# The end of a perceiver layer done by pairs of batches, the first pair beside the attention steps

**Profile.** How to read it: one execution, slowest core, us unless ns; L and a number is a source line. 1 busy time by engine, 2 the same in 40 slices (tenths; PEclk the granted TensorE clock), 3 DMA queues, 4 the chain that set the end, 5 groups by cost and what they waited for, 6 DMA issues and landing times.

```text
span 708.3 us, 20616 instructions
## 1 busy us (share of the span) xinstructions
PE 621.4 (88%) x8641; PEld 412.0 (58%) x8643; DVE 493.3 (70%) x723; ACT 466.0 (66%) x933; POOL 170.3 (24%) x210
## 2 busy tenths in 40 slices
PE   5988999989989997978688677899999989958997
PEld 3356567556556564655465455666666656635665
DVE  5757798878898524466866778879899999233432
ACT  3756787976886884655764635698797898921221
POOL 3263700800700813404401401070160000000000
PEclk9999999999999996699799988999999999987999
DMA  4646773427465550000000002434433233000000
GB/s 113 189 138 239 202 263 131 121 48 271 138 226 160 181 167 0 2 1 0 1 1 1 0 1 45 150 101 142 129 122 103 84 100 107 3 1 1 0 1 15
DMA packets 33238, 65.48 MB, mean 92 GB/s; under 512 B 11610, under 2 KB 19972, under 8 KB 31732
## 3 DMA queue, kind: packets, MB, share of 16 engines
q1 hardware_dynamic: 33148, 64.18, 29.4%
HBM read 42.18 MB, written 21.25 MB: 90 GB/s over the span
## 4 chain that ended last, share of the span: by engine, by line
PE 55%; DVE 22%; ACT 12%; issue 6%; POOL 1%; DMA 1%; SPq 1%; POOLq 0%; DVEq 0%; ACTq 0%
DVE max_part L2243 12%; PE ps L1924 11%; PE ps L1903 6%; ACT probs L2106 6%; PE ps L1845 5%; PE ps L1823 4%; PE ps L1811 4%; PE ps L907 2%; PE ps L908 2%; PE ps L914 2%; PE ps L737 2%; PE ps L689 2%; ACT q_both L2045 1%; PE ps L789 1%; PE ps L807 1%
## 5 line engine op out<-in xcount | busy, mean ns | idle before, releaser
L2243 DVE TENSOR_REDUCE max_part<-ps 128x2 f32<-128x1024 f32 x256 | 301.8, 1218 | 46.4 <-PE ps L1845 45.4
L2106 ACT ACTIVATE probs<-ps 128x512 f32<-128x512 f32 x512 | 275.7, 596 | 76.4 <-PE ps L1903 72.9
L1924 PE MATMUL ps<-probs,vones 128*9 128x128 f32 x4096 | 165.3, 278 | 5.0 <-issue 3.0
L1845 PE MATMUL ps<-kstack,q_both 52*128 52x512 bf16 x512 | 156.9, 392 | 14.1 <-DVE max_part L2243 9.3
L1903 PE MATMUL ps<-q_both,kstack 52*128 52x128 bf16 x2048 | 159.4, 220 | 2.0 <-issue 2.0
L1924 PEld LDWEIGHTS ps<-probs,vones 128*9 128x9 f32 x4096 | 89.6, 90 | 51.7 <-ACT probs L2106 27.3
L1903 PEld LDWEIGHTS ps<-q_both,kstack 52*128 52x128 bf16 x2048 | 109.0, 95 | 11.0 <-issue 7.0
L1845 PEld LDWEIGHTS ps<-kstack,q_both 52*128 52x128 bf16 x512 | 46.6, 94 | 72.8 <-issue 38.7
L2366 POOL CAST k_part<-k_rest 128x512 bf16<-128x512 f32 x28 | 17.2, 613 | 182.1 <-ACT k_rest L2085 181.1
L1823 PE MATMUL ps<-wx_v,ctxT 128*128 128x128 f32 x256 | 37.9, 292 | 5.4 <-DVE vones L2217 2.1
L1823 PEld LDWEIGHTS ps<-wx_v,ctxT 128*128 128x128 f32 x256 | 31.7, 195 | 10.2 <-DVE vones L2217 2.5
(11 more groups left out here) (264 smaller groups left out, 834.9 us busy)
## 6 DMA issues: line engine op xcount, KB each, us to landing
kstack<-k_twice SPq DMA_DIRECT2D x124, 128.0 KB, 2.7
k_twice<-k_part SPq DMA_DIRECT2D x16, 512.0 KB, 5.9
k_once<-k_part SPq DMA_DIRECT2D x16, 512.0 KB, 6.9
kstack<-k_once SPq DMA_DIRECT2D x124, 64.0 KB, 2.6
ctx_dram<-ctxT SPq DMA_DIRECT2D x4, 1024.0 KB, 5.4
ctxT<-ctx_dram SPq DMA_DIRECT2D x4, 1024.0 KB, 7.2
ctx_in<-in_ctx SPq DMA_DIRECT2D x3, 1024.0 KB, 5.7
ctx_in<-in_ctx SPq DMA_DIRECT2D x4, 256.0 KB, 3.9
```

The lines of the kernel that those rows point to most:

```text
L1845: last = pe.matmul(ps[:, BANK_OF["X", n, m][e], :], q_max[head_rows(e, ROWS), p, n % B, :], kstack[head_rows(e, ROWS), n % 2, p, c * BANK: ...
L1924: last = pe.matmul(ps[32 * i:32 * i + VW, ACC, j * P:(j + 1) * P], vones[:, n % 2, t, 4 * j + i, :], probs[:, s % SLOTS, e, 2 * u + p, :], ...
L2106: act.activation(probs[:, s % SLOTS, e, :, :], ps[:, bank_of(("E", s, e)), :].rearrange("p (t q) -> p t q", t=4), ACT.Exp, scale=HD ** -0. ...
L2243: dve.tensor_reduce(max_part[:, m // CHUNKS % 2, m % CHUNKS, :], ps[:, lo:lo + 2, :], AX.X, ALU.max)\
```

**Starting point.**

- median of 3 runs: 705.22 us (703.72 to 707.21)
- profiled execution: time, span: 710.14 us, 708.3 us
- busy over the span: TensorE, VectorE, ScalarE: 88%, 70%, 66%
- chain that ended last, shares: TensorE, VectorE, ScalarE, issue: 55%, 22%, 12%, 6%
- granted TensorE clock, mean of the span: 0.947

**Reference program.**

```python
x = x + xattn(ctx, ctx, layernorm(x), mask)          # ends with: out @ Wo + bo
# spins, on h = layernorm(x), per batch
s = h @ W_spin.T + b_spin
scores = (s @ W_J.T) @ s.T / sqrt(128)
field = softmax(scores) @ s
x = x + tanh(beta * (s + mean(s) @ W_global.T + field))
# experts, on h = layernorm(x)
logits = h @ gate_w                                   # 8 experts
xs = h * sigmoid(max(logits))
y_e = (silu(xs @ rt_gate_e) * (xs @ rt_up_e)) @ rt_down_e
x = x + swiglu_shared(h) + y_[argmax(logits)]
```

**Change tried.** The end goes by two pairs of batches, in operations 256 columns wide. The first pair's output projection, spins and routing up to the rows of expert 0 are put beside steps of batches 6 and 7. After the last step, three fixed tables (one each for TensorE, ScalarE, VectorE) set the order: the first pair's 18 units with the second pair's chain between them, then the second pair's 18 units. Each of TensorE's words names the bank it writes. The `keep_clock` matmuls of the end are gone. The tiles of the end lie in `ctx_in` and `ctxT`. The down products of both pairs gather in bank 0; one addition and one store of all four batches end the kernel as before. The matmul, SiLU and product of a unit are the same operations on half the columns, done 36 times instead of 18.

```diff
-KEEP = {"start": 2, "middle": 4, "spins": 8, "experts": 26}
+KEEP = {"start": 2, "middle": 4}
 BESIDE = {
     "PE": { ...
+           (6, 9): "p_turn:00", (6, 11): "p_out:00", (6, 16): "s_turn:00", (6, 18): "s_spin:00", (6, 19): "s_token:00",
+           (6, 21): "s_pair:00", (6, 24): "s_scores:00", (6, 31): "s_turn_p:00", (7, 2): "s_field:00", (7, 10): "m_turn:00",
+           (7, 12): "m_logits:00", (7, 18): "m_turn_xs:00", (7, 20): "e_mask:00"},
     "ACT": { ...
+            (6, 9): "p_rows:00", (6, 16): "s_rows:00", (6, 18): "s_spinT:00", (6, 21): "s_pairT:00", (6, 25): "s_exp:00",
+            (6, 31): "s_probsT:00", (7, 4): "s_tanh:00", (7, 10): "m_rows:00", (7, 14): "m_tanh:00", (7, 18): "m_xs_rows:00"},
     "DVE": { ...
+            (6, 11): "p_add:00", (6, 12): "s_stats:00", (6, 14): "s_apply:00", (6, 19): "s_tok:00", (6, 20): "s_mean:00",
+            (6, 24): "s_max:00", (6, 28): "s_prob:00", (7, 2): "s_sum:00", (7, 6): "m_stats:00", (7, 8): "m_apply:00",
+            (7, 12): "m_best:00", (7, 13): "m_route:00", (7, 16): "m_scaled:00", (7, 20): "e_rows:00"},
 }
+POOL_END = "s_rstd:00 m_rstd:00 s_rstd:01 m_rstd:01"
+END_PE = """
+    e_up:00@1 e_up:01@2 e_up:02@3 p_turn:01@5 e_down:00@0 p_out:01@6 e_mask:01@4 e_down:01@0 e_up:03@1 e_down:02@0
+    e_up:04@2 s_turn:01@7 e_mask:02@4 e_down:03@0 s_spin:01@5 s_token:01@6 s_pair:01@7 e_up:05@3 s_scores:01@5 e_down:04@0
+    e_up:06@1 e_mask:03@4 e_down:05@0 e_up:07@2 e_up:08@3 s_turn_p:01@7 e_mask:04@4 s_field:01@6 e_down:06@0 e_down:07@0
+    e_up:09@1 e_down:08@0 e_up:010@2 e_mask:05@4 e_up:011@3 e_down:09@0 m_turn:01@5 e_up:012@1 m_logits:01@7 e_down:010@0
+    e_mask:06@4 e_down:011@0 e_up:013@2 e_down:012@0 m_turn_xs:01@6 e_up:014@3 e_mask:07@4 e_up:015@1 e_mask:10@4
...
+    e_down:117@0
+"""
+END_ACT = """
+    e_silu:00 e_silu:01 p_rows:01 e_silu:02 e_silu:03 e_silu:04 s_rows:01 s_spinT:01 s_pairT:01 e_silu:05 s_exp:01
+    e_silu:06 s_probsT:01 e_silu:07 e_silu:08 s_tanh:01 e_silu:09 e_silu:010 e_silu:011 m_rows:01 e_silu:012 m_tanh:01
+    m_xs_rows:01 e_silu:013 e_silu:014 e_silu:015 e_silu:016 e_silu:017 e_silu:10 e_silu:11 e_silu:12 e_silu:13 e_silu:14
...
+END_DVE = """
+    e_act:00 e_act:01 e_act:02 p_add:01 s_stats:01 e_rows:01 s_apply:01 e_act:03 e_act:04 e_rows:02 s_mean:01 s_tok:01
+    s_max:01 e_act:05 e_rows:03 s_prob:01 e_act:06 e_rows:04 e_act:07 e_act:08 s_sum:01 m_stats:01 e_rows:05 e_act:09
+    m_apply:01 e_act:010 e_act:011 m_best:01 m_route:01 e_act:012 e_rows:06 m_scaled:01 e_rows:07 e_act:013 e_act:014
...
-        scratch_at = [HALF]
-        s_T = carve(B, P)
...
+        end_space = [ctx_in[:, :, :].rearrange("p t d -> p (t d)"), ctxT[:, 0, :], ctxT[:, 1, :]]
+        s_T, s_tok, s_eT, s_probs, s_probsT, s_meanrows, m_xs, m_xsT = [
+            space[:, B * P * i:B * P * (i + 1)].rearrange("p (b n) -> p b n", b=B) for space in end_space[0:2] for i in range(4)]
+        halves = [end_space[2][:, 2 * P * i:2 * P * (i + 1)] for i in range(8)]
+        m_xe, m_silu, m_act = halves[0:2], halves[2:5], halves[5:8]
+            def s_scores(l, g):
+                bank = free("s_scores", l, g)
+                pe.wait_ge(*done("s_pairT", l, g))
+                for b in pair(g):
+                    last = pe.matmul(ps[:, bank, b % 2 * P:(b % 2 + 1) * P], s_eT[:, b, :], s_T[:, b, :], start=True, stop=True)
+                last.then_inc(signal("s_scores", l, g), 1)
+            def e_up(g, k):
+                bank = free("e_up", g, k)
+                e = unit_expert(k)
+                pe.wait_ge(*(done("e_rows", g, e) if e < E else done("m_rows", 0, g)))
+                gate, up, _ = unit_weights(k)
+                src = m_xe[e % 2] if e < E else flat(xnT[:, both(g), :])
+                pe.matmul(ps[:, bank, 0:2 * P], gate, src, start=True, stop=True)
+                pe.matmul(ps[:, bank, 2 * P:4 * P], up, src, start=True, stop=True).then_inc(signal("e_up", g, k), 1)
+            def e_down(g, k):
+                pe.wait_ge(*done("e_act", g, k))
+                for b in pair(g):
+                    last = pe.matmul(ps[:, 0, b * P:(b + 1) * P], m_act[k % 3][:, b % 2 * P:(b % 2 + 1) * P], unit_weights(k)[2],
+                                     start=(g == 0 and k == 0 and b == 0), stop=(k == MU - 1 and b % 2 == 1), skip_group_check=True)
+                last.then_inc(signal("e_down", g, k), 1)
+            def end():
+                pe.wait_ge(sem("max_taken"), 2 * STEPS * B)
+                pe.wait_ge(sem("e_taken"), 4 * STEPS * B)
+                pe.wait_ge(*done("m_xs_rows", 0, 0))
+                pe.wait_ge(*done("e_rows", 0, 0))
+                pe.wait_ge(sem("w_e"), loads["w_e"])
+                for kind, l, i in END["PE"]:
+                    work[kind](l, i)
+            def s_exp(l, g):
+                act.wait_ge(*done("s_max", l, g))
+                for b in pair(g):
+                    last = act.activation(s_probs[:, b, :], ps[:, MID_BANK["s_scores", l, g], b % 2 * P:(b % 2 + 1) * P], ACT.Exp,
+                                          bias=s_bias[:, b:b + 1], scale=D ** -0.5, accum_out=s_den[:, b:b + 1])
+                last.then_inc(signal("s_exp", l, g), 1)
+            def e_silu(g, k):
+                act.wait_ge(*done("e_up", g, k))
+                if unit_before(g, k, 3):
+                    act.wait_ge(*done("e_act", *unit_before(g, k, 3)))
+                act.activation(m_silu[k % 3], ps[:, MID_BANK["e_up", g, k], 0:2 * P], ACT.Silu).then_inc(signal("e_silu", g, k), 1)
+            def e_act(g, k):
+                dve.wait_ge(*done("e_silu", g, k))
+                if unit_before(g, k, 3):
+                    dve.wait_ge(*done("e_down", *unit_before(g, k, 3)))
+                dve.tensor_tensor(m_act[k % 3], m_silu[k % 3], ps[:, MID_BANK["e_up", g, k], 2 * P:4 * P], ALU.mult)\
+                   .then_inc(signal("e_act", g, k), 1)
-        def pe_middle1(pe, transposes, keep_clock):
...
             cross_attention(1)
-            pe_middle1(pe, transposes, keep_clock)
+            end()
```

More of the change, by code:

```diff
@@ L217, in in_order @@
     if engine == "POOL":
-        return pieces_of(f"{POOL_FIRST} {POOL_NEXT} {MIDDLE_POOL} {POOL_LAST} {POOL_AFTER}")
-    first, last = [[p for n in batches for k in range(STEPS) for p in beside(engine, n, k)] for batches in ((B - 2, B - 1), (B,))]
-    return first + MIDDLE[engine] + last
+        return pieces_of(f"{POOL_FIRST} {POOL_NEXT} {MIDDLE_POOL} {POOL_LAST} {POOL_AFTER} {POOL_END}")
+    first, last = [[p for n in batches for k in range(STEPS) for p in beside(engine, n, k)]
+                   for batches in ((B - 2, B - 1), range(B, 2 * B))]
+    return first + MIDDLE[engine] + last + END[engine]
 def middle_counts():
@@ L243, in middle_counts, with middle_banks @@
     return counts
-def middle_banks():
-    banks, before, owner = {}, {}, {ACC: ("o_weigh", 0, 1)}
-    for word, piece in zip(MIDDLE_PE.split(), MIDDLE["PE"]):
+def middle_banks(table, owner):
+    banks, before = {}, {}
+    for word, piece in zip(table.split(), pieces_of(table)):
         first = int(word.split("@")[1])
@@ L253, in middle_banks @@
         banks[piece] = first
-        before[piece] = sorted({owner[b] for b in own if b in owner})
+        before[piece] = [] if piece[0] == "e_down" else sorted({owner[b] for b in own if b in owner})
         for b in own:
@@ L361, in sem @@
             return sems[name]
-        NORMS = ("xattn0", "s1", "m1")
+        NORMS = ("xattn0",)
         def nth(signal, tag):
@@ L563, in perceiver, with unit_before @@
         MU = 2 * E + 2
+        def unit_before(g, k, count):
+            at = MU * g + k - count
+            return (at // MU, at % MU) if at >= 0 else None
         def unit_expert(k):
@@ L837, in pe_middle0, with p_turn, p_out @@
                     "c_stack": c_stack, "c_max": c_max, "c_row": c_row}
+            def p_turn(l, g):
+                bank = free("p_turn", l, g)
+                pe.wait_ge(sem("attended"), B + 2 * (g + 1))
+                turn(attn_tok, g, bank).then_inc(signal("p_turn", l, g), 1)
+            def p_out(l, g):
+                bank = free("p_out", l, g)
+                pe.wait_ge(*done("p_rows", l, g))
+                pe.wait_ge(sem("w_o1"), loads["w_o1"])
+                for b in pair(g):
+                    last = pe.matmul(ps[:, bank, b % 2 * P:(b % 2 + 1) * P], xnT[:, b, :], wx[1]["o"][:, :], start=True, stop=True)
+                last.then_inc(signal("p_out", l, g), 1)
@@ new lines, in s_turn, with s_spin @@
+            def s_turn(l, g):
+                bank = free("s_turn", l, g)
+                pe.wait_ge(*done("s_apply", l, g))
+                turn(xn, g, bank).then_inc(signal("s_turn", l, g), 1)
+            def s_spin(l, g):
+                bank = free("s_spin", l, g)
+                pe.wait_ge(*done("s_rows", l, g))
+                pe.wait_ge(sem("w_later"), loads["w_later"])
+                pe.matmul(ps[:, bank, 0:2 * P], wspin[:, :], flat(xnT[:, both(g), :]), start=True, stop=True)\
```

(209 more changed lines are left out.)

154 lines of the change are left out of this document (21 added, 133 removed), and 6 rows, old and new, of the table BESIDE.

**Effect.** Change in run time: -2.6%.

| | before | after |
|---|---|---|
| median | 705.08 us (4 runs) | 687.05 us (4 runs, 684.67 to 688.88) |
| ratio | | 0.974 (95% interval 0.9698 to 0.9781) |
| profiled execution: time, span | 710.14, 708.3 us | 684.67, 682.9 us |
| busy: TensorE, VectorE, ScalarE | 88%, 70%, 66% | 89%, 73%, 69% |
| granted TensorE clock, mean of the span | 0.947 | 0.970 |

The kernel became 18.0 us faster by the medians. Ratios with an interval are of fast runs alone (a run over 1.5% above the fastest of its kernel counts as slow), so they can differ a little from the quotient of two medians. The two profiled spans differ by 25.4 us, which is more than the medians do, so the traces are compared between marks. At step 2 of each batch, and after the last step, ScalarE copies the sums of the batch before (`sums`).

A forecast was written before the change was run, and what follows sets the result against it. VectorE was to set the pace in batches 6 and 7 (7 us more), TensorE's work plus 8 us of stall the end (65 us instead of 86): 14 us less, 691 us, range 683 to 699.

The forecast's parts named there:

- the end shrinks by 21 us: After the last step: the end, 86 us before the store, takes 65 us.
- Two terms of the sum: Steps of batches 6 and 7 take 7 us more; the end takes 65 us instead of 86.
- The steps: forecast 7 us: Batches 6 and 7: half the chain adds 7 us on VectorE, which sets the pace, so the last step ends 7 us later.
- The end: forecast 65 us: After the last step: 57 us if nothing stalls, plus 8 us of stall, against 86 us before.
- 55 us of TensorE work: After the last step: TensorE has 50 us of experts and about 5 us of the second chain.
- 2 us of start: After the last step: 2 us of start, counted in the 57 us without stalls.
- 8 us of stall: In the end: the second chain's 32 to 34 us outlasts 24 us of other work beside it, leaving 8 us.
- a second chain of 32 to 34 us: Beside the first pair's experts: narrower, at full clock, but hops queue behind expert units; 32 to 34 us against 40 before.
- 24 us of work beside it: In the end: 24 us of other work laid beside the second chain.
- some six more: ScalarE in the end: changes between SiLU and exp or tanh, 1.28 us each, some six times more than before.
- The other side: In the end: every second-chain hop holds up TensorE, 40 us exposed, end nearly 85 us, about 712 us; slower 0.04.

**Why the prediction was right.**

The forecast was 691 us with a range of 683 to 699; the kernel took 687.05. It said that half of the chain goes beside the attention steps of batches 6 and 7, where it costs 7 us, and the other half beside the first pair's experts, so that the end shrinks by 21 us. The mechanism was as forecast. Two terms of the sum were off: the steps cost 2.6 us more and the end shrank by 6.4 us more. That the errors partly cancel is luck.

**Main cause.** The chain of dependent operations between the last attention step and the experts no longer lies bare anywhere. Before, it took 35.9 us up to the table load of the first SiLU, in which TensorE was busy for 24.5 us, partly with filler, at a mean granted clock of 0.81, and 50.5 us of experts followed. Now TensorE is busy for 56.89 of the 59.05 us of the whole end, at a granted clock of 1.00. The end is 27.4 us shorter, the steps of batches 6 and 7 are 9.6 us longer, and -17.7 us is what the medians show (-18.0).

**It is the overlap of both halves, not the split.** Three kernels were built with parts of the change. All lengths are of profiled executions: batches 6 and 7 from ScalarE's copy of sums at step 2 of batch 6 to that after the last step; the chain from there to the tanh of the routing; the end from there to its last VectorE operation, with the chain in it.

| | batches 6, 7 | chain to the tanh | end | ratio to before |
|---|---|---|---|---|
| before, four batches wide | 81.7 | 35.7, bare | 87.1 | |
| pairs, nothing overlapped | 82.3 | 24.6, bare | 81.5 | 0.9963 (0.9924 to 1.0003) |
| pairs, only the second chain beside experts | 81.5 | 24.7, bare | 84.6 | 0.9998 (0.9958 to 1.0037) |
| pairs, only the first chain in the steps | 91.3 | 23.6, bare | 79.1 | 1.0073 (1.0035 to 1.011) |
| the change: both | 91.35 | 24.9, beside experts | 59.7 | 0.974 (0.9698 to 0.9781) |

Neither half of the change is a gain by itself. The reason is in the third column: at this width the chain is nearly all latency, so one pair's chain is as long as both side by side, and as long beside expert work as bare. What differs is what TensorE does meanwhile: of the changed kernel's first 27.9 us it is busy for 26.25. Hiding one of two chains leaves the other bare at its full length; hiding the second removes it. Width alone brings at most a few microseconds (702.15 against 705.74 us, with an interval that touches 1): the chain in pairs is 11 us shorter, but 5.4 us of that are lost behind it, perhaps in part because the experts' first units stand behind rows that they do not need; another order was not run. How much of a bare chain's length is due to its lower clock, no run shows; beside the experts, TensorE needs no filler to stay at 1.00.

**The steps: forecast 7 us, measured 9.6.** The forecast took VectorE as what sets the pace and its added work as the price. That work was put well enough: its busy time grew by 4.33 us in batch 6 and 3.37 in batch 7, 7.7 in all. What was left out is waiting: in batch 6 VectorE's idle time also grew, from 2.36 to 4.45 us. Its longest single wait there comes from a held bank. The score matmuls of the first pair's spins take a bank of the ring that the attention scores use, and give it back only after the exp of the pair. TensorE, whose order the program fixes, waited 0.8 us for it (first line: TensorE's waits in batch 6, after), and VectorE's next maximum came 1.01 us late (timeline, second fence):

```profile
PE ps L2026 <- ACT ctx_in L1152: 0.8, 1, 0.8
```

```profile
569.57 3.49 DVE L2352 TENSOR_REDUCE max_part<-ps 128x2 f32<-128x1024 f32 x3 [1.01 <-PE ps L1968]
```

With eight VectorE operations of the pieces done twice (3.64 us more), the two batches grew by 2.82 us. At that rate VectorE's 7.7 us would make 6.0 of the 9.6 us (an estimate). The forecast did not count TensorE there, which was just as full: its busy time grew by 4.37 us in batch 6 and 3.26 in batch 7, 7.6 in all. No run adds TensorE's work alone, so how the price divides between the two engines and the waits is not shown.

**The end: forecast 65 us, measured 59.7.** The forecast added up 55 us of TensorE work, 2 us of start and 8 us of stall, the stall from a second chain of 32 to 34 us against 24 us of work beside it. TensorE's work took 56.89 us, near enough; it was the stall that was too large. TensorE was idle for 2.2 us of the end, of which the largest wait was 0.8 us, at the start. The second chain took 27.9 us, from the last copy of the sums to the turned rows for the second pair's experts (first fence: its last operation; second: the stretch, with TensorE's busy time as its second number):

```profile
647.88 0.38 ACT L2158 ACTIVATE ctxT<-ps 128x256 f32<-128x256 f32 x1 [2.39 <-PE ps L642]
```

```profile
620.38:648.26 27.88, 26.25 (x165) 22.86 (x166) 15.55 (x53) 13.43 (x31) 1.39 (x2) 1.00 0.00 1
```

The order had enough expert units between the hops. A likely reason for the shorter chain is the table loads, though no run varies them: the forecast had some six more, 1.28 us each, because it took every change between SiLU and exp or tanh for a load. The trace has two more, both around the one exp, and none at the two tanh. The Trainium skill (ScalarE: Activation LUTs, "Table sets: the hidden batching unit") says that tables are loaded as sets and that functions of one set need no switch; it lists tanh with exp, and the trace before agrees: its end has exp and then tanh, and its only load is at the SiLU behind them (654.38 us). For tanh beside SiLU the trace is the evidence.

**The other side.** Slower was to come about if the second chain's hops held up TensorE's fixed order so that 40 us of it lay bare, for about 712 us. With that chain laid bare ahead of all experts the kernel took 707.66 us, no faster than before, so the risk was real in its direction: the 9.6 us in the steps are a price paid in advance, and only full overlap pays it back.

**What to carry to other kernels.**

A chain of small dependent operations costs mostly latency: one pair's chain alone took 24 to 25 us, and so did two side by side. Splitting it pays in full only if every part ends up beside work that is there anyway. Test the parts of such a change one at a time before dropping one, since two placements that gain nothing alone gained 18 us together. Price the pieces put beside a full loop by what they add to each engine that is nearly full there, plus the time for which they hold its buffers.

**What the hardware showed that was not expected.**

- A tanh between SiLU operations needed no table load, while an exp between them cost two of 1.28 us. The exp began 0.02 us after its load ended (633.05 + 1.28 to 634.35), and the load 0.02 us after the SiLU before it; the Trainium skill (ScalarE: Activation LUTs, "What ACT_TABLE_LOAD costs") adds a drain of about 1380 ns to each switch, which this case does not show.
- The mean granted clock was below 1.00 in every bare chain although it held filler matmuls (0.81 before; 0.93 in pairs with nothing overlapped, 0.74 with the first chain bare, 0.80 with the second), and stayed at 1.00 in the overlapped end, which has none.
- Two chains of pairs side by side (24.6 us to the tanh of the routing) were quicker than one chain of all four batches (35.7 us).
- Up to the tanh of the routing a pair's chain took 24.9 us beside expert work, and 23.6 and 24.7 us bare: sharing TensorE and ScalarE with expert units made it at most 1.3 us longer.
